# Projection copies of q and k shared between ScalarE and VectorE, with four PSUM buffers in place of two

### What is the reference?

```python
xn = layernorm(x)
def holo_linear(x, basis, phase, amp):            # basis 32x1024, phase and amp 1024x32
    resonance = einsum('bli,hi->blh', x, basis)
    return einsum('blh,oh->blo', resonance, amp * cos(phase))
q, k, v = (split_heads(holo_linear(xn, ...)) for p in "qkv")     # 16 heads of 64
attn = softmax(q @ k.T * 64**-0.5)
attention = holo_linear(attn @ v, ...)
# mixture of experts: 8 experts of width 1408, top 2 by softmax of xn @ gate_w.T,
# weights normalised and times 2.5, and a shared SwiGLU block of width 2816
ffn = sum_e combine[e] * (silu(xn @ wg[e]) * (xn @ wu[e])) @ wd[e] + shared(xn)
out = x + attention + ffn
```

### What does the change do?

The projection has four PSUM buffers and takes them in turn. Copies of q and k from an even buffer stay on ScalarE; those from an odd buffer are done by VectorE. The three `res_sm` results still use buffers 0 and 1, and all v tiles are still copied by ScalarE.

```diff
-    p_pj = [pt(f"p_pj{b}", [128, 512], F32, st1p) for b in range(2)]
+    p_pj = [pt(f"p_pj{b}", [128, 512], F32, st1p) for b in range(4)]
...
-    pj_free = [("s", 0), ("s", 0)]
+    pj_free = [("s", 0), ("s", 0), ("s", 0), ("s", 0)]
...
                 slot = pjflip[0]
-                pjflip[0] ^= 1
+                pjflip[0] = (pjflip[0] + 1) % 4
...
                     dst = q_fm if p == "q" else k_fm
-                    emit("scalar", lambda sc_, dst=dst, c8=c8, tg=tg, pb=p_pj[slot]:
-                         sc_.activation(
-                             dst[:, c8 * T + tg * 512: c8 * T + tg * 512 + 512],
-                             pb[:, :], AF.Copy),
-                         waits=[("t", t_pr)], incs=[("s", 1)])
-                    pj_free[slot] = ("s", cnt["s"])
+                    if slot % 2 == 0:
+                        emit("scalar", lambda sc_, dst=dst, c8=c8, tg=tg, pb=p_pj[slot]:
+                             sc_.activation(
+                                 dst[:, c8 * T + tg * 512: c8 * T + tg * 512 + 512],
+                                 pb[:, :], AF.Copy),
+                             waits=[("t", t_pr)], incs=[("s", 1)])
+                        pj_free[slot] = ("s", cnt["s"])
+                    else:
+                        emit("vector", lambda v_, dst=dst, c8=c8, tg=tg, pb=p_pj[slot]:
+                             v_.tensor_copy(
+                                 dst[:, c8 * T + tg * 512: c8 * T + tg * 512 + 512],
+                                 pb[:, :]),
+                             waits=[("t", t_pr)], incs=[("v", 1)])
+                        pj_free[slot] = ("v", cnt["v"])
```

### What did one profiled run look like?

One profiled execution on the slowest core, in us unless ns is written; L12 is line 12 of the kernel. 1 busy time (PEld: TensorE's weight loads), 2 busy tenths in 40 slices (PEclk: granted clock), 3 DMA queues, 4 the chain that ended last, 5 costly groups with the idle time before them and its releaser, 6 DMA issues.

```text
span 4093.1 us, 46714 instructions; the slowest of 8 cores (4081.0 to 4093.1 us)
## 1 busy us (share of the span) xinstructions
PE 3129.4 (76%) x13923; PEld 1225.9 (30%) x13923; DVE 1810.7 (44%) x2740; ACT 934.3 (23%) x1121; POOL 267.5 (7%) x351
## 2 busy tenths in 40 slices
PE   2444425555555449999999999999999999999996
PEld 1111101111111114434333343433334344434432
DVE  4222253444444434444455444445554444443344
ACT  1333316666666301111000111110001111101100
POOL 1000000000000010000001100000001000001000
PEclk9755559999999759999999999999999999999995
DMA  1000000000000043322222342222224322223305
GB/s 34 16 16 21 11 0 0 1 1 1 1 0 1 11 44 38 43 32 32 31 32 32 38 55 32 32 32 32 32 31 49 45 32 32 31 32 41 37 1 155
DMA packets 254443, 116.10 MB, mean 28 GB/s; under 512 B 233592, under 2 KB 233592, under 8 KB 254208
## 3 DMA queue, kind: packets, MB, share of 16 engines
q0 software_dynamic: 245248, 87.87, 19.3%
q1 hardware_dynamic: 8960, 25.24, 2.0%
HBM read 191.40 MB, written 8.39 MB: 49 GB/s over the span
## 4 chain that ended last, share of the span: by engine, by line
PE 66%; ACT 15%; DVE 9%; issue 7%; DMA 2%; DVEq 1%; POOL 0%; ACTq 0%; SPq 0%; POOLq 0%
PE p_xg L807 19%; PE p_xu L816 19%; PE p_d L849 18%; ACT pTs L631 12%; PE p_st L620 4%; PE p_t L407 2%; DVE acc L857 1%; DMA out<-o 1%; PE p_pj L298 1%; DVE v_aug L348 1%; PE p_t L340 1%; DVE o L900 1%; DVE gbuf L831 1%; DMA wdbuf<-w_down 1%; DVE acc L713 1%
## 5 line engine op out<-in xcount | busy, mean ns | idle before, releaser
L849 PE MATMUL p_d<-gbuf,wdbuf 128*128 128x512 bf16 x3520 | 835.5, 377 | 64.2 <-DVE acc L857 34.7
L807 PE MATMUL p_xg<-xnh_fm,wgbuf 128*128 128x512 bf16 x3520 | 844.8, 383 | 28.1 <-DMA wdbuf<-w_down 27.7
L816 PE MATMUL p_xu<-xnh_fm,wubuf 128*128 128x512 bf16 x3520 | 836.1, 381 | 0.0
L826 ACT ACTIVATE sgt<-p_xg 128x512 bf16<-128x512 f32 x440 | 262.7, 597 | 2179.2 <-PE p_xg L807 1456.9
L831 DVE TENSOR_TENSOR gbuf<-sgt,p_xu 128x512 bf16<-128x512 bf16 x440 | 302.8, 688 | 982.4 <-PE p_xu L816 949.7
L857 DVE TENSOR_TENSOR acc<-acc,p_d 128x512 f32<-128x512 f32 x896 | 617.1, 689 | 257.2 <-PE p_d L849 242.7
L631 ACT ACTIVATE pTs<-p_st,bias 128x2048 bf16<-128x2048 f32 x256 | 503.6, 1967 | 337.1 <-PE p_st L620 327.5
L807 PEld LDWEIGHTS p_xg<-xnh_fm,wgbuf 128*128 128x128 bf16 x3520 | 346.3, 99 | 453.0 <-issue 45.4
L816 PEld LDWEIGHTS p_xu<-xnh_fm,wubuf 128*128 128x128 bf16 x3520 | 346.0, 98 | 420.9 <-issue 10.3
L849 PEld LDWEIGHTS p_d<-gbuf,wdbuf 128*128 128x128 bf16 x3520 | 284.5, 96 | 610.6 <-issue 391.2
L620 PE MATMUL p_st<-q_fm,k_fm 64*128 64x512 bf16 x1024 | 161.9, 391 | 314.5 <-ACT pTs L631 314.1
(11 more groups left out here) (200 smaller groups left out, 1194.4 us busy)
## 6 DMA issues: line engine op xcount, KB each, us to landing
wgbuf<-w_gate POOLq DMA_DIRECT2D x88, 256.0 KB, 11.8
wubuf<-w_up POOLq DMA_DIRECT2D x88, 256.0 KB, 12.3
wdbuf<-w_down POOLq DMA_DIRECT2D x88, 256.0 KB, 12.8
x_tm<-x SPq DMA_DIRECT2D x16, 512.0 KB, 3.5
x<-x SPq DMA_DIRECT2D x16, 512.0 KB, 4.3
out<-o SPq DMA_DIRECT2D x16, 512.0 KB, 5.2
wgbuf<-sw_gate POOLq DMA_DIRECT2D x22, 256.0 KB, 9.0
wubuf<-sw_up POOLq DMA_DIRECT2D x22, 256.0 KB, 9.5
```

Of the source, the lines that this page charges most:

```text
L807: emit("tensor", lambda te, buf=buf, loc=loc, c=c, tg=tg: te.matmul(p_xg[:, :], wgbuf[buf][:, loc * 1024 + c * 128: loc * 1024 + c * 128 + ...
L816: emit("tensor", lambda te, buf=buf, loc=loc, c=c, tg=tg: te.matmul(p_xu[:, :], wubuf[buf][:, loc * 1024 + c * 128: loc * 1024 + c * 128 + ...
L826: emit("scalar", lambda s, ss=ss: s.activation(sgt[ss][:], p_xg[:, :], AF.Silu), waits=[("t", t_xg), sgt_free[ss]], incs=[("s", 1)])
L849: first=(li == 0), last=(li == len(grp) - 1): te.matmul(pb[:, :], wdbuf[buf][:, li * 1024 + dc * 128: li * 1024 + dc * 128 + 128], gbuf[bu ...
```

### How long did it take before?

| | |
|---|---|
| time, median of 3 runs | 4090.73 us |
| lowest of the runs | 4090.17 us |
| profiled execution, time | 4094.66 us |
| profiled execution, span of the slowest core | 4093.1 us |
| TensorE busy | 3129.4 us, 76% |
| VectorE busy | 1810.7 us, 44% |
| ScalarE busy | 934.3 us, 23% |
| the 64 q and k copies (L324) | 597 ns each |
| first projection, first to last start | 145.2 us to 541.3 us |

### What did the forecast say?

The prediction took ScalarE's back-to-back q and k copies as the bound; cutting 11.8 us to some 7.3 us saves 4.5 us in each of four groups, 18 us in all, giving 4073 us, range 4063 to 4085 us.

### Faster or slower?

Faster: a run takes 0.56% less time than it did.

The changed kernel takes 4070.36 us (median of 10 runs), the kernel before 4092.76 us beside it (10 runs): 22.4 us less, a ratio of 0.9944 with a 95% interval of 0.9934 to 0.9955.

A forecast was written before the change was run, and what follows sets the result against it.

The forecast's parts named there:

- ScalarE's copies bound the q and k part: First stage, q and k projection: ScalarE runs all sixteen copies back to back, each matmul waiting for a buffer, 0.745 us a tile.
- The saving of 4.5 us a group: First stage, q and k stretch of each group: 11.8 us becomes some 7.3 us, 18 us saved in four groups.
- VectorE at 0.863 us a tile: First stage, VectorE's eight q and k copies a group: one every 0.863 us, 6.9 us in all.
- TensorE between 0.43 and 0.58 us a tile: First stage, q and k matmuls at about half clock, once they need not wait: 6.9 to 9.3 us a group.
- The v part: First stage, v tiles with chained transposes and copies: 26 us a group, same work and same order.
- The other side: Stages after the first: granted clock rises later, some tens of microseconds more at half clock, a loss, to about 4105 us.

### Why was the prediction right, and what was off in it?

The kernel became 22.4 us faster, from 4092.76 to 4070.36 us; 4073 us was forecast, with 4063 to 4085 us as the range. **The main cause: ScalarE alone emptied all sixteen q and k tiles of each token group from PSUM, one every 0.745 us, and with VectorE taking half of them and four buffers between them and TensorE a group's q and k part fell from 12.4 to 12.7 us to 7.0 to 7.1 us.** From the first q matmul of a group to its last v copy, the four groups together took 169.1 us before and 146.8 us after, 22.3 us less (medians of the cores).

- **ScalarE's copies bound the q and k part.** Right. With four buffers but all copies left on ScalarE, TensorE ran up to 2.3 us ahead and the part stayed at 12.4 to 12.7 us, and on the cores with a mean granted clock of 0.909 or more the whole kernel was 0.7 to 1.5 us shorter, against 24.9 us with the whole change: buffers alone bring nothing where one engine copies without a pause. With all copies on VectorE it was 12.4 us to the first v tile's copy, while ScalarE idled 12.65 us.
- **Both halves of the change are needed.** The prediction summed them as one and gave no price for either. With two engines and two buffers each engine waited 0.82 to 0.83 us per tile for its next matmul, and the part was 11.4 to 12.0 us. Of the 169.1 us of the four groups that took off 4.0 us, the buffers alone took off 0.1 us or less, and both together 22.3 us.
- **The saving of 4.5 us a group was mis-sized; it is 5.5.** The forecast took the old part as 11.8 us, which counts only ScalarE's copies, and the new one as 7.3 us, start included. Counted alike, from the first q matmul to the first v copy, the old part has 0.47 us at its head and 0.2 us and more at its end, and is 12.4 to 12.7 us: most of the missing 1.0 us. The new one is 7.0 us, as VectorE's last copy runs beside the next v tile. Four times 1.0 us is the difference between 18 and 22 us.
- **VectorE at 0.863 us a tile.** Right: the copies into bf16 took 0.691 us and started 0.863 us apart, just as its f32 copies of 512 columns elsewhere in the kernel had. ScalarE's copies took 0.597 us and started 0.745 us apart, a gap of 0.15 us. In this kernel each instruction on these two engines waits for the end of the one before; no run takes that wait away, so that it is the reason for the gap is not shown. The Trainium skill, "ScalarE: Activation LUTs", section "What ACT_TABLE_LOAD costs", states that such instructions overlap by about 93 ns when they are back to back; this trace doesn't show that for these copies.
- **TensorE between 0.43 and 0.58 us a tile.** The lower figure held: at the granted clock of 0.50, the 1.2 GHz level, eight k matmuls and the v matmul after them started (159.07 - 155.61) / 8 = 0.43 us apart, though a single one is shown with 0.58 us or more. Half of VectorE's 0.863 us is also 0.43 us, so in the k half the copies alone would give the same spacing: ScalarE waits 0.27 us for TensorE, and VectorE never more than its 0.17 us. That TensorE itself can do it is shown by rows of the kernel before, in the output projection on core 0, at the same granted clock of 0.50 and with the engine waiting for no copy between the matmuls:

```profile
1451.48 3.57 PE L692 MATMUL p_a<-o_heads,basT_o 128*32 128x512 bf16 x8 [1.16 <-DVE o_heads L675]
```

Eight matmuls took 3.57 us, so they started (3.57 - 0.58) / 7 = 0.43 us apart. The forecast named both figures and reckoned with the lower one without such a row; at 0.58 us the gain would have been some 10 us by its own sum. The Trainium skill, "TensorEngine Tiling (Array Packing)", section "PSUM Bottleneck", advises to empty PSUM with both ScalarE and VectorE, for the case that the matmuls have been made faster by tiling and the copy becomes the bottleneck. No matmul is tiled here, but the copy was the bottleneck, and the trace agrees, from 12.4 to 7.0 us, on condition that the matmuls have buffers to run ahead in.

- **The v part was to stay as it was.** Right: from the first v copy to the last copy into `v_aug` it took 29.5 to 29.9 us before and 29.3 to 30.0 us after. The forecast's 26 us was the length of a window inside it; as the part stayed the same, that cost nothing. This chain of transposes and copies is four times as long as the q and k part now is.
- **The other side, a granted clock that rises later behind the shifted work and costs more than the gain.** It did not come: attention gave back 0.6 us, and the output projection, where the clock rose earlier, gave another 3.0 us.

In the pair of profiled executions the median core ended about 28 us earlier (the slowest 25.9 us), more than the 22.4 us between the medians of the runs. Of these 28 us, 22.3 us lie in the four groups. The output projection was 3.0 us shorter though nothing in it was changed. The experts' stage was 2.9 us shorter with the same instructions; its single cores ranged from 2584.2 to 2593.3 us in the kernel before, and a kernel with no copy moved had a median of 2588.3 us, between the 2590.1 and 2587.2 us of the pair, so I count that as scatter. Attention gave 0.6 us back. That the 22.4 us between the medians of the runs is so near the 22.3 us of the groups is therefore in part luck: the time goes by the slowest core, and core 5, the slowest in both profiled executions, got 1.2 us of the output projection's 3.0.

### What carries over to other kernels?

Where one engine empties matmul results without a pause while another idles, price the stretch by the slower engine's start-to-start time for its share, and by TensorE's start-to-start time at the clock that the stretch really has; take the larger. Count the head and tail of the stretch alike before and after. In this kernel the split paid only with a second buffer for each copying engine, since with one each copy waited for its own next matmul (11.4 to 12.0 us against 7.0 us), and more buffers without a second engine only let TensorE run ahead of results that were taken no sooner.

### What did the runs show of the hardware that was not expected?

The output projection became 3.0 us shorter (109.8 to 106.8 us on the median core) though nothing in it was changed. These are its matmuls on core 0 (count, busy us and mean ns, then idle time), before and after:

```profile
L692 PE MATMUL p_a<-o_heads,basT_o 128*32 128x512 bf16 x32 | 12.6, 565 | 4.0 <-ACT res_bf L699 2.8 <-DVE o_heads L675 1.2
```
```profile
L700 PE MATMUL p_a<-o_heads,basT_o 128*32 128x512 bf16 x32 | 9.2, 440 | 4.0 <-ACT res_bf L707 2.8 <-DVE o_heads L683 1.2
```

And the windows in which they lie, of the kernel before and of the changed one, at the same distance from the last exponential:

```profile
1440.00:1460.00 20.00, 11.19 (x23) 2.74 (x23) 5.29 (x8) 0.93 (x2) 0.00 (x0) 0.50 0.00 0
1460.00:1480.00 20.00, 13.05 (x31) 3.19 (x31) 9.45 (x14) 1.41 (x3) 0.00 (x0) 0.67 0.00 0
```
```profile
1418.00:1438.00 20.00, 10.60 (x29) 2.94 (x30) 5.40 (x8) 1.17 (x2) 0.00 (x0) 0.61 0.00 0
1438.00:1458.00 20.00, 12.04 (x31) 2.71 (x29) 12.03 (x18) 1.17 (x2) 0.00 (x0) 0.73 0.00 0
```

The granted clock was 0.50 and 0.67 before, 0.61 and 0.73 after: on core 0 the same 32 matmuls met more of the 2.4 GHz level and took 440 in place of 565 ns. They come in four sets of eight; a set took 3.57 us at the 1.2 GHz level and 1.89 us at the 2.4 GHz level. Before, three sets ran at the lower level and one at the higher, after it was one and three.

This doesn't go by how much earlier the work came. With two engines and two buffers, where the first stage ended only 4 us earlier, the stretch was 106.8 us too. With all copies on VectorE, where it ended 1.1 us later, it was 107.1 us. What the eight profiled executions have in common is who copies: in the three with all q and k copies on ScalarE the matmuls took 562 to 566 ns on every core, and in the five with VectorE copying 438 to 441 ns, or 502 ns on two cores of the changed kernel and three of its repetition. So the 3.0 us go with VectorE taking copies, though the last of these lie some 900 us before the place where the time changes. Why the clock rose earlier there was not tested and stays open.
